# Query and key rows of two attention layers copied tile to tile, splits made from the products, row products set singly

### What is the reference?

```python
def _L0_attn_ref(...):
    xn = layer_norm(x, in_ln_w, in_ln_b)
    q, k, v, p, y = jnp.split(xn @ W_in.T + b_in, [D_EXP, 2 * D_EXP, 3 * D_EXP, 4 * D_EXP], axis=-1)
    q, k, v = (to_heads(q), to_heads(k), to_heads(v))          # 16 heads of 16
    smear = jax.nn.sigmoid(smear_factor)[None, :, None, None]
    k = (1 - smear) * k + smear * k_prev
    pos = jnp.cumsum(jax.nn.sigmoid(y).transpose(0, 2, 1), axis=-1)
    mask = causal - (pos[..., :, None] - pos[..., None, :])
    scores = jnp.einsum('bhid,bhjd->bhij', q / s, k / s) / np.sqrt(D_HEAD) + mask
    o = jnp.einsum('bhij,bhjd->bhid', jax.nn.softmax(scores, axis=-1), v)
    return layer_norm(jax.nn.silu(p) * o @ W_out.T, out_ln_w, out_ln_b)

def _L1_attn_ref(...):                                          # 16 heads of 8
    q, k, v = heads of (x @ Wq + bq, x @ Wk + bk, x @ Wv + bv)
    ctx = softmax(q k^T * SCALE) v
    output = _lin(_merge_heads(ctx), Wo, bo)
    rq, rk, rv = heads of (output @ Wrq + brq, past @ Wrk + brk, past @ Wrv + brv)
    rctx = softmax(rq rk^T * SCALE) rv                          # for each of 2 past sets
    gate = jax.nn.sigmoid(_lin(jnp.concatenate([output, recursive_output], axis=-1), Wg, bg))
    return output * (1.0 - gate) + recursive_output * gate
```

### What does the change do?

Layer 0's query and key parts are no longer stored and loaded: each part is copied from its tile straight into each of its places in `l_QS` and `l_KS`, 12 copies of 256 KB, each issued when its part is made; the cumulative positions go the same way, in three copies issued by ScalarE, without a scratch tensor. The order of the projection's weight columns is changed to fit. GpSimd zeroes the two tiles only after VectorE has done its first small operations (`gates_in`). Layer 1 does the same with 12 copies of 128 KB and 6 for the queries to the past; the keys of the past still go through DRAM, stored while the first attention runs. Layer 1's splits of queries, keys and past keys become separate, and take the product from PSUM instead of a copy of it; the past keys' product comes first. In all three attentions the four row products of a head are set one by one between the weighing products and the value products, which are issued in two halves of their columns. The constant products change from 24 to 12 ahead of layer 0's attention, from 12 to 6 ahead of each of the others (the default of `keepers` goes from 2 to 1), from 10 to 12 in layer 1's projection and from 6 to 8 between its attentions.

```diff
+    def copy(self, eng, part, source):
+
+        for n, first in enumerate(self.runs_of):
+            for a in range(RUN):
+                if PART_AT_PLACE[first + a] == part:
+                    rows = self.every(self.offsets[n], self.dh * a, self.dh)
+                    eng.dma_start(rows, source).then_inc(self.loaded[n], 16)
+
...
                 if tail is not None:
                     tail.load(sp, d)
-                for j, done in enumerate((high, middle, low)):
-                    for side in range(2):
-                        sp.wait_ge(done[side], 1)
-                        store(side, j)
                 sp.wait_ge(QS.zeroed, 1)
                 sp.wait_ge(KS.zeroed, 1)
-                written_all(0, (0, 1))
-                QS.load(sp, 0, scr["qk"][0, 0])
-                written_all(1, (0, 1))
-                KS.load(sp, 0, scr["qk"][0, 1])
-                QS.load(sp, 1, scr["qk"][0, 0])
-                KS.load(sp, 2, scr["qk"][0, 1])
-                written_all(0, (2,))
-                QS.load(sp, 2, scr["qk"][0, 0])
-                written_all(1, (2,))
-                KS.load(sp, 1, scr["qk"][0, 1])
-                some = core.dram["ones"].unsqueeze(1).broadcast_to([PARTS, HEADS, SEQ])
-                sp.dma_start(QS.every(L0_EXTRA, 0, PARTS), some).then_inc(QS.filled, 16)
-                sp.dma_start(KS.every(L0_EXTRA, PARTS, PARTS), some).then_inc(KS.filled, 16)
-                sp.wait_ge(pos_lo, 1)
-                sp.dma_start(scr["pos"].rearrange("j b h t -> h (j b) t"), pparts[:]).then_inc(pos_written, 16)
-                sp.wait_ge(pos_written, 16)
-                sp.dma_start(KS.every(L0_EXTRA, 0, PARTS), scr["pos"][:, 0]).then_inc(KS.filled, 16)
+                for j, done in enumerate((high, middle, low)):
+                    for side, rows_in in enumerate((QS, KS)):
+                        sp.wait_ge(done[side], 1)
+                        rows_in.copy(sp, j, both(parts[:, j], side))
+                    if j == 0:
+                        some = core.dram["ones"].unsqueeze(1).broadcast_to([PARTS, HEADS, SEQ])
+                        sp.dma_start(QS.every(L0_EXTRA, 0, PARTS), some).then_inc(QS.filled, 16)
+                        sp.dma_start(KS.every(L0_EXTRA, PARTS, PARTS), some).then_inc(KS.filled, 16)
...
                 a.activation(pparts[:, 0], pos[:], ACT.Copy).then_inc(pos_hi, 1)
+                a.wait_ge(pos_hi, 1)
+                a.wait_ge(KS.zeroed, 1)
+                a.dma_start(KS.every(L0_EXTRA, 0, 1), pparts[:, 0, :]).then_inc(KS.filled, 16)
                 a.wait_ge(pos_rest, 1)
                 a.activation(pparts[:, 1], pos[:], ACT.Copy).then_inc(pos_mid, 1)
+                a.wait_ge(pos_mid, 1)
+                a.dma_start(KS.every(L0_EXTRA, 1, 1), pparts[:, 1, :]).then_inc(KS.filled, 16)
+                a.wait_ge(pos_lo, 1)
+                a.dma_start(KS.every(L0_EXTRA, 2, 1), pparts[:, 2, :]).then_inc(KS.filled, 16)
...
+                g.wait_ge(gates_in, 1)
                 QS.zero(g)
                 KS.zero(g)
...
                 def turn(u, outs):
 
                     pe.wait_ge(mx_split, u + 1)
+                    if u > 0:
+                        pe.wait_ge(mx_kept, u)
                     if outs > 0:
...
-                def values(m, part):
-
-                    if part == 0:
+                def values(m, part, halves=(0, 1)):
+
...
+                            lo, hi = halves[0] * qn // 2, (halves[-1] + 1) * qn // 2
                             r = 32 * (j * SETS + k)
                             held = (m * U + j) % HELD
-                            mm = pe.matmul(core.ps[r:r + 32, 6, q0:q0 + qn], VS[:, held, kt, :], PT[:, held, off:off + qn], start=(part == 0), stop=(part == ROUNDS - 1), skip_group_check=True)
-                    if part == ROUNDS - 1:
+                            mm = pe.matmul(core.ps[r:r + 32, 6, q0 + lo:q0 + hi], VS[:, held, kt, :], PT[:, held, off + lo:off + hi], start=(part == 0 and halves[0] == 0), stop=(part == ROUNDS - 1), skip_group_check=True)
...
-                    if ahead < HEADS:
-                        rows(ahead, (0, 1))
+                    more = ahead < HEADS
+                    if more:
+                        rows(ahead, (0,))
                     weigh(h, 0)
-                    if ahead < HEADS:
-                        rows(ahead, (2, 3))
+                    if more:
+                        rows(ahead, (1,))
+                    if h >= U:
+                        values(h // U - 1, h % U, (0,) if more else (0, 1))
+                    if more:
+                        rows(ahead, (2,))
                     if ahead % UNIT == 0 and ahead <= HEADS:
                         turn(turns, outs)
                         turns += 1
                     weigh(h, 1)
-                    if h >= U:
-                        values(h // U - 1, h % U)
+                    if more:
+                        rows(ahead, (3,))
+                        if h >= U:
+                            values(h // U - 1, h % U, (1,))
...
+    def scalar_high(self, a, product, bias, scale=1.0):
+
+        a.activation(self.parts[:, 0], product, ACT.Identity, scale=scale, bias=bias).then_inc(self.high, 1)
+
+    def scalar_middle(self, a, bias):
+
+        a.wait_ge(self.rest, 1)
+        a.activation(self.parts[:, 1], self.src[:], ACT.Identity, bias=bias).then_inc(self.middle, 1)
+
+    def less_high(self, v, product, scale):
+
+        v.wait_ge(self.high, 1)
+        v.scalar_tensor_tensor(out=self.src[:], in0=product, scalar=scale, in1=self.parts[:, 0], op0=ALU.mult, op1=ALU.subtract).then_inc(self.rest, 1)
+
+    def less_middle(self, v, bias):
+
+        v.wait_ge(self.rest, 1)
+        v.wait_ge(self.middle, 1)
+        v.scalar_tensor_tensor(out=self.parts[:, 2], in0=self.src[:], scalar=bias, in1=self.parts[:, 1], op0=ALU.add, op1=ALU.subtract).then_inc(self.low, 1)
...
-                sp_.store(sp, 0, scr[0])
                 sp.wait_ge(QS.zeroed, 1)
                 sp.wait_ge(KS.zeroed, 1)
-                sp_.stored(sp, 0, (0, 1))
-                QS.load(sp, 0, scr[0, 0])
-                KS.load(sp, 0, scr[0, 1])
-                QS.load(sp, 1, scr[0, 0])
-                KS.load(sp, 2, scr[0, 1])
-                sp_.store(sp, 1, rscr[0][1:2], slice(1, 2))
-                sp_.stored(sp, 0, (2,))
-                QS.load(sp, 2, scr[0, 0])
-                KS.load(sp, 1, scr[0, 1])
+                for split, rows_in, j in ((queries, QS, 0), (queries, QS, 1), (keys, KS, 0), (keys, KS, 1), (queries, QS, 2), (keys, KS, 2)):
+                    sp.wait_ge(split.made[j], 1)
+                    rows_in.copy(sp, j, split.parts[:, j])
                 sp.dma_start(KS.every(L1_MAXIMA, 0, PARTS), core.dram["ones"].unsqueeze(1).broadcast_to([PARTS, HEADS, SEQ])).then_inc(KS.filled, 16)
-                sp_.stored(sp, 1)
+                for rows_in in (QS, KS):
+                    for came in rows_in.loaded:
+                        sp.wait_ge(came, 16 * rows_in.copied)
...
+                pe.matmul(R, w[:, 3], pastT[:], start=True, stop=True).then_inc(past_made, 1)
+                pe.wait_ge(kept, 1)
+                pe.matmul(Q, w[:, 0], core.XT[:], start=True, stop=True).then_inc(q_made, 1)
+                pe.matmul(K, w[:, 1], core.XT[:], start=True, stop=True).then_inc(k_made, 1)
+                for out, x, wv in ((OWN, core.XT, w[:, 2]), (PAST_V, pastT, w[:, 4])):
                     for q in range(QT):
-                        m = pe.matmul(core.ps[:, 6, q * P:(q + 1) * P], x[:, q * P:(q + 1) * P], wv, start=True, stop=True)
-                    m.then_inc(made, 1)
-                for _ in range(10):
+                        m = pe.matmul(out[:, q * P:(q + 1) * P], x[:, q * P:(q + 1) * P], wv, start=True, stop=True)
+                    m.then_inc(v_made, 1)
+                for _ in range(12):
...
+                past.stored(sp, range(PARTS))
                 for n in range(len(KEY_RUNS)):
                     KR.load(sp, n, rscr[0, 1])
                 sp.dma_start(KR.every(L1_MAXIMA, 0, PARTS), d["no_rows"].unsqueeze(1).broadcast_to([PARTS, HEADS, SEQ])).then_inc(KR.filled, 16)
                 sp.dma_start(KR.every(L1R_MAXIMA, 0, PARTS * PAST_SETS), d["set_rows"].unsqueeze(1).broadcast_to([PARTS * PAST_SETS, HEADS, SEQ])).then_inc(KR.filled, 16)
-                sp_.store(sp, 0, rscr[0][0:1])
-                sp_.stored(sp, 0, (0, 1))
-                QR.load(sp, 0, rscr[0, 0])
-                QR.load(sp, 1, rscr[0, 0])
-                sp_.stored(sp, 0, (2,))
-                QR.load(sp, 2, rscr[0, 0])
+                for j in range(PARTS):
+                    sp.wait_ge(queries.made[j], 1)
+                    QR.copy(sp, j, queries.parts[:, j])
+                for came in QR.loaded:
+                    sp.wait_ge(came, 16 * QR.copied)
...
-        attention(core, "l0a", causal_plan(), QS, KS, (L0_EXTRA, PARTS), buf["V"], buf["O"], weights_ahead, gate_silu, keepers=4)
```

(70 more changed lines are left out.)

133 lines of the change are left out of this document (46 added, 87 removed).

### What does the profiler show before the change?

The page is one execution under the profiler, slowest core; times in us unless marked ns, Lnnn a source line. Parts: engine busy times, 40 slices in busy tenths (PEclk is TensorE's granted clock), DMA queues, the critical chain, the costliest instruction groups (busy, mean ns, idle before and its releaser), DMA issues. The chain is left out here.

```text
span 1265.4 us, 18189 instructions; the slowest of 8 cores (1258.8 to 1265.4 us)
## 1 busy us (share of the span) xinstructions
PE 1064.9 (84%) x6124; PEld 594.2 (47%) x6124; DVE 527.4 (42%) x1736; ACT 542.0 (43%) x2255; POOL 231.5 (18%) x705
## 2 busy tenths in 40 slices
PE   3547743996986589999999999999999999997874
PEld 2124422222223235555566666666666666664543
DVE  0725464752744711111244443443443444434444
ACT  0314412461562214444455554555554555543321
POOL 0301242110212300000012211211221222213331
PEclk9778876997996679999999999999999999999997
DMA  7561003002000010000000000000000000000000
GB/s 172 147 167 36 1 1 89 2 1 67 3 2 1 0 50 1 1 1 1 1 2 1 2 1 1 1 1 1 1 1 2 1 2 1 1 1 1 1 1 8
DMA packets 24357, 24.48 MB, mean 19 GB/s; under 512 B 4664, under 2 KB 22443, under 8 KB 23611
## 3 DMA queue, kind: packets, MB, share of 16 engines
q1 hardware_dynamic: 24254, 23.23, 6.8%
HBM read 19.70 MB, written 3.33 MB: 18 GB/s over the span
## 5 line engine op out<-in xcount | busy, mean ns | idle before, releaser
L1819 PE MATMUL ps<-rnn_busy,ident_bf 128*128 128x512 bf16 x1470 | 407.7, 379 | 0.0
L2021 ACT ACTIVATE rnn_act<-ps 64x1 f32<-64x1 f32 x1024 | 167.4, 163 | 300.6 <-PE ps L1928 284.3
L2240 DVE SCALAR_TENSOR_TENSOR rnn_history<-rnn_act,tail_sign 128x1 f32<-128x1 f32 x512 | 112.3, 219 | 434.0 <-ACT rnn_act L2023 433.7
L1929 PE MATMUL ps<-rnn_history,early_rnn_wh 128*128 128x1 f32 x1024 | 195.8, 261 | 0.0
L1928 PEld LDWEIGHTS ps<-rnn_history,early_rnn_wh 128*64 128x64 f32 x1024 | 97.8, 134 | 202.4 <-DVE rnn_history L2240 175.2
L1819 PEld LDWEIGHTS ps<-rnn_busy,ident_bf 128*128 128x128 bf16 x1470 | 153.9, 120 | 65.8 <-issue 4.1
L1929 PEld LDWEIGHTS ps<-rnn_history,early_rnn_wh 128*128 128x128 f32 x1024 | 152.2, 188 | 7.6
L1928 PE MATMUL ps<-rnn_history,early_rnn_wh 128*64 128x1 f32 x1024 | 141.4, 207 | 0.9 <-DVE rnn_history L2240 0.9
L2023 ACT ACTIVATE rnn_act<-ps 128x1 f32<-128x1 f32 x512 | 87.7, 171 | 12.3
L587 PE MATMUL ps<-l_KS,l_QS 128*128 128x512 bf16 (+1 forms) x192 | 65.2, 365 | 18.0 <-DMA l_QS<-l0a_mparts 7.0
L578 PE MATMUL ps<-busy,ident_bf 128*128 128x512 bf16 x96 | 35.0, 453 | 32.9 <-PEq L155 32.9
(11 more groups left out here) (493 smaller groups left out, 1437.6 us busy)
## 6 DMA issues: line engine op xcount, KB each, us to landing
ex_w_in<-in_L_ffn_w_in SPq DMA_DIRECT2D x4, 512.0 KB, 7.9
ex_w_out<-in_moe_w_outT SPq DMA_DIRECT2D x4, 512.0 KB, 8.7
tail_w_in<-in_L_attn_W_in SPq DMA_DIRECT2D x1, 1552.0 KB, 9.8
scratch_qk<-l0p_parts SPq DMA_DIRECT2D x6, 256.0 KB, 3.3
l_QS<-scratch_qk SPq DMA_DIRECT2D x3, 512.0 KB, 8.6
l_KS<-scratch_qk SPq DMA_DIRECT2D x3, 512.0 KB, 9.8
w_routed<-in_moe_wT SPq DMA_DIRECT2D x1, 1024.0 KB, 6.6
early_moe_up<-in_moe_gate_upT SPq DMA_DIRECT2D x1, 1024.0 KB, 6.1
```

The lines of the kernel that those rows point to most:

```text
L1819: pe.matmul(idle_ps, core.ident_bf[:], busy[:], start=True, stop=True)
L1929: pe.matmul(ff[:, k:k + 1], wh[:, 0, :], history[:, k:k + 1], start=False, stop=True, skip_group_check=True).then_inc(summed, 1)
L2021: a.activation(act[hf * RNN_H:(hf + 1) * RNN_H, k % 2, 1:2], gates[:, k:k + 1], ACT.Tanh).then_inc(bent_s, 1)
L2240: v.scalar_tensor_tensor(out=history[:, k + 1:k + 2], in0=act[:, k % 2, 1:2], scalar=w.sign[:], in1=act[:, k % 2, 0:1], op0=ALU.add, op1=A ...
```

### What were the times without the change?

| stretch (us of the span) | what runs | PE busy | DVE busy | granted clock | DMA GB/s |
|---|---|---|---|---|---|
| 50 to 60 | layer 0 projection, splits | 10.00 of 10 | 7.79 | 0.93 | 113 |
| 60 to 70 | row loads | 0.36 of 10 | 3.84 | 0.75 | 242 |
| 70 to 76 | row loads | 0.00 of 6 | 0.00 | 0.50 | 221 |
| 90 to 100 | layer 0 attention starts | 3.29 of 10 | 3.54 | 0.79 | 190 |
| 120 to 140 | layer 0 attention | 18.37 of 20 | 10.09 | 1.00 | 3 |
| 216 to 220 | row loads of layer 1 | 0.00 of 4 | 0.00 | 0.50 | 278 |
| 240 to 260 | layer 1 attention | 17.94 of 20 | 16.01 | 1.00 | 1 |
| 304 to 308 | row loads, past states | 0.74 of 4 | 0.00 | 0.50 | 229 |
| 340 to 360 | attention to the past | 18.02 of 20 | 15.12 | 1.00 | 1 |

### What happened to the run time?

The edit saved 1.4% of the run time.

The kernel takes 1253.2 us (median of 4 runs, 1249.5 to 1253.9) instead of 1269.5 us (4 runs, 1269.0 to 1272.5): a ratio of 0.9861, 95% interval 0.9836 to 0.9886, so 16 us faster where 37 were forecast. The time lies outside the forecast range of 1221 to 1246 us. Now and then an execution of any of these kernels takes longer, with a lower granted clock on the cores of one die; the medians leave such executions out.

The account below looks back on a forecast made before the run. The first 390 us were taken as a serial chain of stages between barriers, so gains add: 17 + 7 + 3 + 8 + 2 = 37 us, giving 1233 us, 8 times in 10 between 1221 and 1246.

Parts of the forecast that it names:

- Layer 0's projection, forecast 17 us: Layer 0's projection: without the store and the position's round trip, and with the memset later, the barrier falls near 60, 17 us earlier.
- That distance stays: Layer 0's attention: the distance from the barrier to the first maxima stays unchanged; only the barrier moves.
- Layer 1's projection, forecast 5 us from the copies: Layer 1's projection: twelve copies issued from 206.6 take about 7 us and land near 215, gaining 5 us.
- Before the attention to the past, forecast 3 us: Stage before the past attention: splits straight from the product and no store save about 3 us.
- Six constant products fewer, forecast 2 us for one attention: Layer 1, ahead of its attention: six constant products fewer give 2 us.
- The order of the products, forecast 10 us: Attentions: singly placed rows let VectorE and TensorE run together; 8 us in two attentions, 2 us in layer 0.
- some 12 heads: Two attentions: 0.35 us gained from each of some 12 heads in each, 8 us.
- The rival on the other side: Both layers: copies at a third of the seen rate, halved value products costing 10 us; 1282 us; chance of slower 0.02.

### Why was the prediction wrong?

The main cause of the outcome is layer 0's projection stage. It fell from 43.75 to 25.90 us, and undoing its three parts one at a time gave the stage back 8.4 us (position rows through DRAM again), 6.0 us (GpSimd's memset early again) and 2.6 us (row parts through DRAM again). The gain of 16 us is about that of this stage; what the other stages gained and lost sums to 2.55 us lost. The sign was right and the size was wrong: 37 us were forecast. Three terms make up most of what is missing: the order of the attention's products came out some 7 us short, layer 1's projection 7 us and the stage between its attentions 6 us.

**Layer 0's projection, forecast 17 us, right in size.** It got 17.85 us shorter. The prediction named the position's round trip and the rows' store in one breath. The run with the position rows alone sent through DRAM shows which one counted: the barrier waited 7.8 us for a 48 KB store that stood in line behind 3 MB of row copies. The rows' own store, undone alone, cost 2.6 us at the barrier. The memset's later place was worth 6.0 us. VectorE's last normalisation fell from 6.95 to 0.35 us; one of the keys' operations now meets the memset and takes 3.33 us instead of 0.49, as foreseen, but little of that was seen at the barrier.

**"That distance stays", from the barrier to the first maxima: it grew.** The lead of layer 0's attention, from the barrier to its first exponential, went from 22.55 to 23.75 us. The copies were taken to land near 61.5 us, 13 us from 48.5. They moved 216 GB/s from 50 to 60 us, not the 242 of the estimate, and 204 from 60 to 66, the first weight loads among them; TensorE waited for them until 66.09 us on core 0. Its first row product now stands 8.8 us behind the barrier instead of 7.5, with half of the constant products ahead of it. The loads of later weights, which stand ahead of the maxima on SyncE's queue, held it for longer too: the last of them is issued 16.6 us behind the first instead of 14.5, and 15.8 with the position rows through DRAM, where the copies have drained before the barrier. On three of the eight cores the maxima were ready only after the last of these loads was issued. How the 1.2 us divide between the two is open.

**Layer 1's projection, forecast 5 us from the copies: 2.2 us lost. This is the step that failed first.** Twelve copies were to take about 7 us and to land some 8 us behind the first issue. They were issued when expected, 7.0 us into the stage, and landed 15.4 us later. The copies were taken to run at the rate of the loads. With nothing beside them they move 113 to 123 GB/s at a DMA share of 0.55, where the loads moved 181 to 375 GB/s from 214 to 220 us. A copy of one part has 8 rows of partitions in layer 1, and a load of two parts had 16. With the same parts through DRAM the projection took 21.35 us in loads of 16 rows and 25.50 in loads of 8, so the 8 rows (with half the bytes a transfer) cost 4.15 us there and 2.5 us between the attentions. Layer 0's copies have 16 rows and showed a share of 1.05 to 1.08. Against DRAM loads of 8 rows, copying from the tile did save 1.7 and 2.8 us; the halved rate ate more than that in the first stage and most of it in the second.

**Before the attention to the past, forecast 3 us: 2.95 us lost.** The first copy was issued 9.8 us into its stage and the first load had been issued 13.8 us into it, so the time that was to be saved was there. Issuing six copies instead of three loads, and their landing, used it up: the barrier came at 19.5 us instead of 16.6. Besides the rate, the prediction passed over a wait that the diff adds. A copy's source is a tile of the stage, so the stage may not end before the copy has landed, and SyncE waits for that at the end of both stages. Before the change a part of the last loads of this stage landed behind the barrier, beside the constant products of the attention (131 GB/s from 307 to 309 us, with the barrier at 307.2). With the copies left as they are and only this wait gone (their sources moved to memory that outlives the stage), stage and lead together took 35.1 us instead of 37.45 in the projection and 31.0 instead of 33.2 here. The whole kernel took 1247.7 us, a ratio of 0.9837 (0.9792 to 0.9882) that overlaps the change's 0.9861, so the stages and not the whole time show this. These 4.55 us and the 8-row rate overlap, and no run had both mended, so what the two are worth together stays open.

**Six constant products fewer, forecast 2 us for one attention: the leads of both attentions of layer 1 got shorter, by 2.3 and 2.0 us.** On core 0 the first row product of layer 1 comes 2.5 us behind the barrier instead of 4.8. No run put the constant products back alone. For the attention to the past the gain was not counted. It is what hides the loss of layer 1's first stage: projection and lead together came out at 37.45 us against 37.55 before.

**The order of the products, forecast 10 us: 2.7 us.** The mechanism was right: on TensorE a head went from 3.52 to 3.07 us. Mis-sized was the term of "some 12 heads" at 0.35 us in two attentions and 2 us in layer 0. With the old order put back alone, the bodies of layer 1's attentions grew by 2.1 and 2.0 us, and layer 0's fell by 1.4. From exponential to exponential in layer 1's own attention (core 0, before and after), the first four heads, which have no value products yet, got 0.72 us longer together, the next seven 2.97 us shorter, and the rest hardly changed. The prediction named the cost of halving without taking it from a row: a set of value products takes TensorE 1.07 us whole and 2 x 0.64 us in halves, so each head pays 0.21 us. Where TensorE had waited for VectorE, that is paid out of the wait. In layer 0, where the mean reduction is 0.49 us instead of 0.69, seven of the eight heads from the fifth on got 0.16 to 0.43 us longer from exponential to exponential (core 0). The loss there fits that cost but was not isolated: no run had the new order with whole value products.

**What the prediction did not cover.** The start of the span was 1.95 us longer and the part behind the recurrence 2.10 us longer than before. The start lay between 31.2 and 33.6 us in all profiled executions of this study, the one before the change among them at 31.65, so the difference is likely one between executions. The end lay at 40.05 to 43.3 us in the executions with the change or a variant of it and at 39.7 before; the cause stays open.

The rival on the other side, copies at a third of the rate of the loads, came near for layer 1, where the rate was about half, but took both layers alike; layer 0's copies ran near the rate of its loads (216 GB/s from 50 to 60 us, against 234 from 60 to 76 before).

### To carry to other kernels

Before forecasting that one transfer replaces another at the same rate, compare the outermost sizes of both patterns as well as the bytes: here transfers of 8 rows of partitions kept the DMA engines busy for half of the time, from a tile and from DRAM alike, and 12 copies took 15.4 us to land instead of some 8. When a round trip through DRAM goes away, look for the small transfer that stands last in the queue (48 KB held the barrier for 7.8 us when sent through DRAM) and for the wait that a tile as source adds at the end of a stage. A gain read from one steady iteration is worth only the iterations that have all the parts in question, less the cost of cutting an instruction in two.

### What did the runs show of the hardware?

- Transfers of 8 rows (128 KB) showed a DMA share of 0.40 to 0.59 where they ran alone, whether the source was a tile or DRAM. From a tile they moved 107 to 123 GB/s; from DRAM mostly 110 to 147 GB/s on cores 0 and 1 and up to 213 on core 7. Those of 16 rows from a tile showed 1.05 to 1.08 and 205 to 255 GB/s from 50 to 58 us of layer 0; loads of 16 rows in layer 1 before the change a share up to 1.22 and up to 375 GB/s.
- Two memsets in a row on GpSimd (3.51 us each) held an operation of VectorE that reads and writes float32 tiles for 6.95 us, through both; one that read PSUM beside the same memsets kept its 0.75 us (42.20 us in the profile after).
- Behind the recurrence, on core 0, the clock granted to TensorE came back from 1.2 to 2.4 GHz later in the profile after than before. The windows of core 0 around the final products, before and after:

```profile
1246.00:1251.00 5.00, 4.77 (x17) 4.01 (x18) 1.64 (x6) 2.05 (x3) 0.00 (x0) 0.65 0.04 11
1251.00:1256.00 5.00, 5.00 (x33) 4.61 (x32) 3.53 (x12) 1.53 (x4) 0.00 (x0) 1.00 0.00 2
```

```profile
1229.00:1234.00 5.00, 4.19 (x10) 2.91 (x11) 1.22 (x4) 1.95 (x3) 0.00 (x0) 0.50 0.04 11
1234.00:1239.00 5.00, 5.00 (x19) 4.34 (x18) 1.64 (x5) 0.41 (x2) 0.00 (x0) 0.53 0.00 0
1239.00:1244.00 5.00, 5.00 (x32) 4.61 (x31) 3.50 (x12) 1.51 (x4) 0.00 (x0) 1.00 0.00 0
```

The clock stood at 0.50 and 0.53 for the first 10 us of the products, where before it was at 0.65 and then 1.00. The longer end goes with it over the cores: after the change three cores had an end of 43.2 to 43.8 us at a mean granted clock of 0.66 to 0.67 (from 25 to 8 us before the end of the span), the other five 39.9 to 42.1 us at 0.70 to 0.75. Why the clock came back later there was not tried.
